# One-hot rows of places for the second expert layer: made by GpSimd in phase C and kept in DRAM

### What is the reference?

```
def _L3_ffn_ref(x, router_w, router_bias, gate_w, up_w, down_w, sgate_w, sup_w, sdown_w):
    flat = x.reshape(B * T, D)                                    # 4096 x 256
    scores = softmax(flat @ router_w.T + router_bias)             # 32 experts
    topk_scores, topk_idx = top_k(scores, 4)
    topk_scores = topk_scores / clip(topk_scores.sum(-1), 1e-12)
    h = silu(einsum('nd,ehd->neh', flat, gate_w)) * einsum('nd,ehd->neh', flat, up_w)
    expert_out = einsum('neh,edh->ned', h, down_w)
    out = (take(expert_out, topk_idx) * topk_scores[:, :, None]).sum(1)
    return out + silu(flat @ sgate_w.T) * (flat @ sup_w.T) @ sdown_w.T
x = x + tanh(g_ffn[3]) * _L3_ffn_ref(_layernorm(x), ...)
```

### Which lines change?

The place is the rank modulo 128, since every expert's pairs start at a multiple of 128 slots; so it is known per batch in phase C. After each rank VectorE now makes the places as numbers, GpSimd compares them with a row of 0 to 127 (8 operations of 128x128 a batch), and SyncE stores the 8 rows (256 KB) to DRAM. Phase D loads them chunk by chunk into a ring of four buffers, the first four ahead of the expert weights, and a chunk is now one batch (4 choices x 2 tiles of tokens). VectorE there makes the rows of blocks alone. `xt[1]`, one half of the shared expert's input, serves as buffer for the rows in phase C; its load moves from phase C to the start of phase D.

```
 # phase D (expert_layer; finish is true for the second expert layer)
+                PR = 4 if finish else 2
+                by_place = s_("by_place", [P, PR, PAIR, P], F16)
                     def _(sp):
                         if finish:
-                            sp.dma_start(wd[:], w_experts[:, :, WS:WN].rearrange("e p n -> p e n")).then_inc(downs_loaded, 16)
+                            sp.dma_start(xt[1], r.turned[:, :, 512:1024]).then_inc(second_loaded, 16)
+                            for c in range(chunks):
+                                if c >= PR:
+                                    sp.wait_ge(pairs_used, c - PR + 1)
+                                sp.dma_start(by_place[:, c % PR, :, :], r.places[:, c, :, :]).then_inc(places_loaded[c % PR], 16)
+                                if c == PR - 1:
+                                    sp.dma_start(wd[:], w_experts[:, :, WS:WN].rearrange("e p n -> p e n")).then_inc(downs_loaded, 16)
                         sp.wait_ge(experts_ready, 1)
...
                         def find_tokens(c):
                             pe.wait_ge(pairs_made, c + 1)
+                            if finish:
+                                pe.wait_ge(places_loaded[c % PR], 16 * (c // PR + 1))
...
                         for n in range(8):
+                            if finish and n == 4:
+                                pe.wait_ge(second_loaded, 16)
                             shared_in(first + n // 4, n % 4)
...
                             for i in range(PAIR):
-                                k, t = (PAIR * c + i) // T, (PAIR * c + i) % T
-                                dve.tensor_scalar(by_place[:, c % 2, i, :], count16[:, 0:P], partf[:, 0, k, t:t + 1], None, ALU.is_equal)
+                                if finish:
+                                    k, t = i // 2, 2 * c + i % 2
+                                else:
+                                    k, t = (PAIR * c + i) // T, (PAIR * c + i) % T
+                                    dve.tensor_scalar(by_place[:, c % PR, i, :], count16[:, 0:P], partf[:, 0, k, t:t + 1], None, ALU.is_equal)
                                 ins = dve.tensor_scalar(by_block[:, c % 2, i, :], ...)
 # phase C
+                place_rows = xt[1].rearrange("p c n -> p (c n)").bitcast(F16).rearrange("p (b i n) -> p b i n", b=2, i=8)
                             if i == 8:
                                 sp.wait_ge(e_turned_stored, 16 * 4)
-                                for g in range(2):
-                                    sp.dma_start(xt[g], rd.turned[:, :, 512 * g:512 * g + 512]).then_inc(next_loaded, 16)
+                                sp.dma_start(xt[0], rd.turned[:, :, 0:512]).then_inc(next_loaded, 16)
...
+                            if on(i - 3):
+                                sp.wait_ge(e_place_rows, i - 2)
+                                sp.dma_start(rd.places[:, i - 3, :, :], place_rows[:, (i - 3) % 2, :, :]).then_inc(e_places_stored[(i - 3) % 2], 16)
...
-                        sp.wait_ge(next_loaded, 48)
+                        sp.wait_ge(next_loaded, 32)
+                        for i in range(2):
+                            sp.wait_ge(e_places_stored[i], 16 * (B // 2))
...
+                        def rows_of_places(b):
+                            if b == 0:
+                                ... (count16 = 0 to 127)
+                            pool.wait_ge(e_placed, b + 1)
+                            if b >= 2:
+                                pool.wait_ge(e_places_stored[b % 2], 16 * (b // 2))
+                            for k in range(4):
+                                for t in range(2):
+                                    ins = pool.tensor_scalar(place_rows[:, b % 2, 2 * k + t, :], count16, place_f[:, b % 2, k, t:t + 1], 0.0,
+                                                             ALU.is_equal, ALU.add)
+                            ins.then_inc(e_place_rows, 1)
                         for i in range(-4, B + 3):
+                            if on(i - 3):
+                                rows_of_places(i - 3)
...
                         def e_rank(b):
                             route_rank(dve, link, rd, b, fbank, fr.taken(("rk", b)), fr.count(("rk", b)))
+                            if b >= 2:
+                                dve.wait_ge(e_place_rows, b - 1)
+                            link(dve.tensor_copy(place_i[:, 0, :, :], rd.rank[:, :, 2 * b:2 * b + 2]))
+                            link(dve.tensor_scalar(place_i[:, 1, :, :], place_i[:, 0, :, :], P - 1, None, ALU.bitwise_and))
+                            dve.tensor_copy(place_f[:, b % 2, :, :], place_i[:, 1, :, :]).then_inc(e_placed, 1)
```

More of the change, by code:

```diff
@@ L179, in __init__ @@
                 self.turned = nc.dram_tensor(f"{tag}_turned", (P, C, T * P), F32, kind="Internal").ap()
+                if K > 1:
+                    self.places = nc.dram_tensor(f"{tag}_places", (P, B, 2 * K, P), F16, kind="Internal").ap()
                 self.results = nc.dram_tensor(f"{tag}_results", (self.NB * P, D), F32, kind="Internal").ap()
@@ L1422, in expert_layer @@
                 token = s_("token", [P, T])
-                by_place = s_("by_place", [P, 2, PAIR, P], F16)
+                PR = 4 if finish else 2
+                by_place = s_("by_place", [P, PR, PAIR, P], F16)
                 by_block = s_("by_block", [P, 2, PAIR, NB], F16)
@@ L1462, in expert_layer @@
                         downs_loaded = sem(ctx, f"{tag}_downs_loaded")
+                        places_loaded = [sem(ctx, f"{tag}_places_loaded{i}") for i in range(PR)]
+                        second_loaded = sem(ctx, f"{tag}_second_tokens_loaded")
                         added = sem(ctx, f"{tag}_added")
@@ L1521, in find_tokens @@
                             pe.wait_ge(pairs_made, c + 1)
+                            if finish:
+                                pe.wait_ge(places_loaded[c % PR], 16 * (c // PR + 1))
                             for i in range(PAIR):
                                 n = PAIR * c + i
-                                ins = pe.matmul(acc[:, ac.slot(name), 0:NB], by_place[:, c % 2, i, :], by_block[:, c % 2, i, :],
+                                ins = pe.matmul(acc[:, ac.slot(name), 0:NB], by_place[:, c % PR, i, :], by_block[:, c % 2, i, :],
                                                 start=(n == 0), stop=(n == PAIR * chunks - 1), skip_group_check=True)
@@ L1821, in build @@
                 junk = sb(ph, "c_junk", [P, 8, 256])
+                count = mask_i[:, 0, 0:P].bitcast(F32)
+                count16 = mask_i[:, 0, P:P + P // 2].bitcast(F16)
+                place_i = mask_i[:, 1, 0:16].rearrange("p (i k t) -> p i k t", i=2, t=2)
+                place_f = mask_i[:, 1, P:P + 16].bitcast(F32).rearrange("p (b k t) -> p b k t", b=2, t=2)
+                place_rows = xt[1].rearrange("p c n -> p (c n)").bitcast(F16).rearrange("p (b i n) -> p b i n", b=2, i=8)
                 hidden = probs[:].rearrange("p s j k n -> p (s j k n)").rearrange("p (s i n) -> p s i n", s=2, i=4)
@@ L1885, in build @@
                     e_turned_stored = sem(ctx, "c_e_turned_stored")
+                    e_placed = sem(ctx, "c_e_placed")
+                    e_place_rows = sem(ctx, "c_e_place_rows_made")
+                    e_places_stored = [sem(ctx, f"c_e_places_stored{i}") for i in range(2)]
                     n_queries = sem(ctx, "c_n_queries_ready")
@@ L1973, in _ @@
                         pool.tensor_copy(ident_bf[:], ident[:]).then_inc(made, 1)
+                        def rows_of_places(b):
+                            if b == 0:
+                                pool.wait_ge(masked, 1)
+                                nr.wait_full(pool, ("sgu", T - 1))
+                                pool.iota(count, [[1, P]], base=0, channel_multiplier=0, allow_small_or_imprecise_dtypes=True).then_inc(made, 1)
+                                pool.wait_ge(made, 9)
+                                pool.tensor_copy(count16, count).then_inc(made, 1)
+                                pool.wait_ge(made, 10)
+                            pool.wait_ge(e_placed, b + 1)
[6 more added lines that the diff above has]
+                            ins.then_inc(e_place_rows, 1)
                         for i in range(-4, B + 3):
+                            if on(i - 3):
+                                rows_of_places(i - 3)
                             if on(i + 2):
```

### What does the profiler show before the change?

The page is one execution under the profiler, slowest core; times in us unless marked ns, Lnnn a source line. Parts: engine busy times, 40 slices in busy tenths (PEclk is TensorE's granted clock), DMA queues, the critical chain, the costliest instruction groups (busy, mean ns, idle before and its releaser), DMA issues. The chain is left out here.

```text
span 4347.0 us, 78119 instructions
## 1 busy us (share of the span) xinstructions
PE 3999.8 (92%) x29168; PEld 2818.8 (65%) x29168; DVE 2324.2 (53%) x7158; ACT 1777.8 (41%) x3733; POOL 946.8 (22%) x1118
## 2 busy tenths in 40 slices
PE   7999999999999999999998899988999998769996
PEld 4666666666666666666665589976666666438963
DVE  4555655565556546555655422225566666474445
ACT  4445554554454455545542211112444444313420
POOL 2221222122212212221221011111100000005567
PEclk9999999999999999999999999999999999879998
DMA  3000000000000000000000169960000100028964
GB/s 114 1 6 6 8 6 4 9 8 6 3 8 8 4 6 8 9 3 6 6 6 35 41 224 332 336 205 13 30 23 23 33 21 11 13 71 296 334 194 146
DMA packets 136623, 284.25 MB, mean 65 GB/s; under 512 B 19968, under 2 KB 90176, under 8 KB 127680
## 3 DMA queue, kind: packets, MB, share of 16 engines
q1 hardware_dynamic: 84944, 200.03, 13.1%
q0 software_dynamic: 18336, 50.09, 3.9%
q10 hardware_dynamic: 32976, 29.13, 1.9%
HBM read 229.12 MB, written 50.07 MB: 64 GB/s over the span
## 5 line engine op out<-in xcount | busy, mean ns | idle before, releaser
L459 POOL TENSOR_SCALAR a_wide_p<-a_wide_p,a_w_inv 128x512 f32<-128x512 f32 x512 | 354.8, 705 | 1430.4 <-DVE a_w_inv L1085 1430.4
L877 ACT ACTIVATE a_wide_p<-a_wide_p,a_row_min 128x512 f32<-128x512 f32 x512 | 363.5, 712 | 6.0 <-DVE a_row_min L1080 2.8
L1080 DVE CUSTOM_DVE_ANT_0 a_wide_p<-ring,a_neg_keys 128x512 f32<-128x512 f32 x434 | 285.0, 688 | 124.7 <-PE ring L543 124.3
L1155 DVE TENSOR_REDUCE a_q_pad<-ring 128x4 f32<-128x1024 f32 x256 | 301.4, 1220 | 90.1 <-PE ring L689 88.2
L543 PE MATMUL ring<-a_qk 64*128 64x512 f32 x868 | 288.5, 640 | 19.6 <-DVE a_wide_pt L1090 15.4
L934 ACT ACTIVATE a_probs<-ring 128x1024 f32<-128x1024 f32 x256 | 250.4, 1018 | 76.5 <-PE ring L703 76.5
L1574 PE MATMUL ring<-b_xgt,b_we 128*128 128x128 f32 x2016 | 235.5, 275 | 0.5 <-DVE b_xgt L1737 0.5
L1574 PEld LDWEIGHTS ring<-b_xgt,b_we 128*128 128x128 f32 x2016 | 230.2, 192 | 0.8 <-DVE b_xgt L1737 0.7
L2642 DVE CUSTOM_DVE_ANT_0 c_junk<-ring,c_neg_mask 128x256 f32<-128x256 f32 x512 | 181.4, 420 | 89.2 <-PE ring L2172 89.2
L573 PE MATMUL ring<-a_wide_pt,a_v 128*64 128x256 f32 x1792 | 219.5, 387 | 0.0
L551 PEld LDWEIGHTS ring<-shared_w,a_kv_t 128*128 128x128 f32 x1568 | 185.0, 192 | 20.0 <-issue 12.3
(11 more groups left out here) (464 smaller groups left out, 8400.2 us busy)
## 6 DMA issues: line engine op xcount, KB each, us to landing
b_we<-in_experts SPq DMA_DIRECT2D x63, 1536.0 KB, 9.0
d_we<-in_experts SPq DMA_DIRECT2D x159, 256.0 KB, 4.5
d_results<-d_yb ACTq DMA_DIRECT2D x159, 128.0 KB
b_results<-b_yb ACTq DMA_DIRECT2D x63, 128.0 KB, 8.7
a_cb<-in_ctx SPq DMA_DIRECT2D x16, 256.0 KB, 2.8
b_turned<-a_heads_t SPq DMA_DIRECT2D x16, 256.0 KB
b_rows<-a_heads SPq DMA_DIRECT2D x16, 256.0 KB
shared_x<-b_turned SPq DMA_DIRECT2D x8, 512.0 KB, 5.3
```

The source lines that it names most:

```text
L459: ins = pool.tensor_scalar(wide_p[:, h % 4, t, :], wide_p[:, h % 4, t, :], w_inv[:, t, h:h + 1], 1.0, ALU.mult, ALU.mult)
L877: ins = act.activation(wide_p[:, h % 4, t, :], wide_p[:, h % 4, t, :], ACT.Exp, scale=-1.0, bias=row_min[:, h, t:t + 1], accum_out=row_sum ...
L1080: dve.tensor_tensor_reduce(wide_p[:, h % 4, t, :], wbank(name), neg_keys[w % 2][:], -0.125, 3.0e38, ALU.add, ALU.min, row_min[:, h, t:t + ...
L1155: dve.tensor_reduce(q_pad[:, :, 2 * i:2 * i + 2, HD].rearrange("p t h -> p h t"), s, AX.X, ALU.max, negate=True).then_inc(nr.taken(name), 1)
```

### How long did it take before?

| what | before |
|---|---|
| span | 4347.0 us |
| TensorE busy (PE) | 3999.8 us, 92% |
| VectorE busy (DVE) | 2324.2 us, 53% |
| GpSimd busy (POOL) | 946.8 us, 22% |
| granted clock of TensorE, 3500 to 3600 us (phase C) | 1.00 |
| granted clock, 3848.6 to 3904 us (head of phase D) | 0.81 |
| first one-hot row starts / last product of the head ends | 3848.6 / 3904.2 us |
| expert blocks, 3921 to 4180 us: TensorE busy, DMA share | 251.5 us, 0.95 |
| GpSimd TENSOR_SCALAR 128x512 f32 in phase A, mean of one | 705 ns |
| store of 256 KB to d_rows in phase C, issue to landing | 2.2 us |
| load of 4096 KB to d_wd at the start of phase D, issue to landing | 13.7 us |

### What happened to the run time?

Change in run time: -0.23%.

The changed kernel takes 4337.7 us, the median of 16 runs (4331.68 to 4346.06), beside 4347.13 us for the kernel before in the same series. The ratio is 0.9977, with a 95% interval of 0.9970 to 0.9985: about 10 us faster (6.5 to 13 by the interval). The profiled execution has a span of 4335.0 us.

The account below looks back on a forecast made before the run. Bounds: VectorE's one-hot rows, for which TensorE waits, in phase D's head, and the last batch's routing chain on VectorE ending phase C. Sum: -14 + 4.5 = -9.5 us, up to 1 us lost elsewhere: 4337.5 us, range 4331 to 4345.

Parts of the forecast that it names:

- The gain in the head: Head of phase D: taking the rows of places off VectorE was expected to save 14 us.
- TensorE's waits: Head of phase D: of 21.4 us waiting for rows, about 1.3 us and nearly all of another 9.8 us go.
- its shared products: Head of phase D: TensorE's shared expert products were to get shorter, worth another 3 to 4 us.
- The reason given for the shorter products: Head of phase D: shared groups take 5.2 us after a wait, 3.6 us otherwise; most should then take 3.6 us.
- The cost in the middle of phase C: Three added VectorE operations, about 0.65 us a batch, fall into the 1.72 us wait for logits and cost nothing.
- The feared case: Phase C: GpSimd's rows delay VectorE's mask passes some 2.4 us in each of 13 batches, about 4369 us; slower had chance 0.06.
- The end of phase C: Only the last batch is exposed: copies, rows and store follow its rank, ending phase C 4.5 us later.
- the row on GpSimd: Phase C: each of eight rows a batch estimated at 0.3 us from 705 ns for 128x512; 2.4 us of rows.
- The store: End of phase C: storing the last batch's 256 KB of rows was to take some 2.5 us.

### Why was the prediction right in the sum and wrong in two of its terms?

The kernel became faster because TensorE no longer waits for VectorE to make the rows of places in the head of phase D. With those rows put back on VectorE, and all else as changed, the head went from 39.1 us back to 55.5 and the kernel to 4355.8 us, 1.0013 of the kernel before instead of 0.9977.

**Forecast 4337.5 us, measured 4337.7.** That the two are so close is luck: the sum was 2.6 us short on the side of the gain and 2.9 us on the side of the loss, and these nearly cancel. The interval of the measured gain alone runs from 6.5 to 13 us.

**The gain in the head: forecast 14 us, measured 16.6.** What bounds the stretch was seen rightly: VectorE sets the pace while it makes two rows a column, and TensorE sets it once it makes one. The forecast took about 11 us of TensorE's waits away, and 3 to 4 us of its shared products (it kept 14 of these 14.1 to 15.1 us). The waits fell by 10.7 us, from 21.4 to 10.7, much as forecast. The mis-sized term is TensorE's products: the shared ones fell by 4.7 us, from 37.8 to 33.1, and those on the one-hot rows, which the sum did not have, by 1.4 us, from 13.4 to 12.0.

The reason given for the shorter products is not borne out: that a shared group takes 5.2 us after a wait and 3.6 us otherwise, so that most take 3.6 us once the waits go. With the rows put back on VectorE, TensorE waited 27.2 us, and all five shared groups behind a wait of 2.11 us still took 3.64 us; the granted clock of the head was 0.91, as against 0.90 with the change and 0.81 before. So the clock was higher without the waits having gone, and why it was higher than before stays open. In that run it was worth nothing: the products were 5.8 us shorter than before the change (32.0 us, not 37.8), the waits 5.8 us longer (27.2, not 21.4), and the head 55.5 us, as long as before. Beside that run, at nearly the same clock, the whole gain is waiting: 27.2 us against 10.7, with the two kinds of products at 44.9 and 45.1 us.

The head after the change can be added up as TensorE's own chain: 2.0 us until the first chunk's rows are made, 2.9 us for the first two chunks, which still wait for VectorE, 5.0 us for a shared group still at a lower clock, six turns of 4.7 us, each two chunks (1.3 to 1.4 us) and a shared group (3.6 us) that overlap a little, and 1.2 us for the last two chunks: 39.1 us.

**The cost in the middle of phase C: forecast nothing, measured nothing.** The three small VectorE operations a batch went into the wait for the logits, which fell from 1.72 to 1.07 us late in the phase. From phase C's first gather to the eleventh rank it is 777.4 us before and 777.0 after. The feared case, that GpSimd's rows hold up VectorE's mask passes, did not come about: the rows do run beside the mask passes, and the passes' median is 419 ns in both traces.

**The end of phase C: forecast 4.5 us, measured 7.4.** The steps were the right ones: copies, rows, store, and only the last batch exposed. (Counted from the rank, 0.65, 2.4 and 2.5 us end 4.2 us behind the old end of the shares, not 4.5.) The mis-sized one is the row on GpSimd. It was estimated at 0.3 us, scaled down from 705 ns for 128x512, so 2.4 us for eight; they took 5.57 us, 0.70 us each. So a row of 128 columns cost as much as phase A's operation of 512. In a run that put other forms on GpSimd, 128 columns took 0.60 to 0.74 us whether f16 or f32, with one operation or two, where no long product of VectorE ran beside them; 512 columns took 1.57 to 2.0 us there, so that the columns cost nothing is not shown. The store was over-estimated slightly, 2.0 us for 2.5. With the last batch's rows on VectorE, which needs 1.39 us for the eight, the stretch from the last rank to phase D was 5.4 us and not 10.0.

The Trainium skill's GPSIMD Engine Reference, section "Elementwise — side-by-side cycle accounting", names costs of each instruction: the dispatch through two software hops, and the join of eight cores. This case's 705 ns at 512 columns and 597 to 744 ns at 128 would fit a large fixed part, but in the trace after the change GpSimd's CAST of 128x128 took 289 ns and its MEMSET of 128x32 114 ns. So hops and join alone do not make the 0.70 us, and what else this operation pays for stays open.

**What stays open.** The stretch behind the head was 5.6 us shorter after the change in the two traces. Its own code was not altered, but the change also issues the blocks' weights later: the first such load starts at 3889.7 us, not 3838.0. Its blocks took 253.7 us in the one trace of the kernel before and 249.5 to 251.8 us in those of the changed kernel and its three variants. All four load them in the new order, so that order may be the cause, or with one trace of before it may be scatter; no run puts the loads back alone. The measured terms of the change, -16.6 and +7.4, give -9.2 us without it, beside -9.4 us between the medians, but the interval of 6.5 to 13 us has room for either.

### What carries over to other kernels?

Work that moves off the pacing engine gains down to the next engine's own chain: add up that chain in full, with all of its products. A higher clock of an engine that waits is not a gain by itself, and that the clock rises when the waits go should not be taken for granted. Work that is moved into the shadow of a pipeline is paid for in its last turn, where nothing covers it: here 7.4 us of a 16.6 us gain went back there, and by the trace 4.6 us of them are saved by leaving only the last batch's rows on VectorE, which the kernel's time is too coarse to show. A price on GpSimd should be taken from a row of the same operation and shape, since here 128 columns cost as much as 512 in another phase.

### What did the runs show of the hardware?

GpSimd and VectorE disturb each other in some pairs. A GpSimd operation of 128 columns that takes 0.60 to 0.74 us took 1.58 and 1.69 us when it ran beside VectorE's product of two tile operands of 128x1024, 1.2 us long; others between them took 0.71 and 0.60 us under the same load of transfers (DMA share 1.01 to 1.09 throughout). The other way round, in the last batch of phase C, VectorE's compare for the chosen experts took 0.56 us beside GpSimd's rows and 0.43 us in the kernel before, and the way from the last rank but one to the last rank was 7.39 us instead of 6.86. The forecast had no term for this. The Trainium skill's GPSIMD Engine Reference, section "Specifications", says that GpSimd shares its SBUF interfaces with VectorE and contends with VectorE instructions that read two SBUF inputs. The long operations here agree with that; no run took the VectorE instruction away to test it. In the middle of phase C the same rows showed no cost (777.0 us for 777.4); VectorE has waits there, but that these hide it is not tested.

The end of phase C scatters, and the granted clock of TensorE with it. From its last gather to the last rank it took 282.0 us before, 280.8 after, and 285.7 to 285.8 in the three variants of the changed kernel; between 3600 and 3700 us their clock was 0.94 to 0.95, against 0.98 and 1.00. The spans of single executions therefore can't be compared to a few microseconds; what a change does is read from its own stretches.
